# Gated cross attention and switch-head attention on one core: the last batch's scores ahead of an output projection, and the copies of the head sums split over two engines

**Profiler page.** One profiled execution on the slowest core, in us unless ns is written; L12 is line 12 of the kernel. 1 busy time (PEld: TensorE's weight loads), 2 busy tenths in 40 slices (PEclk: granted clock), 3 DMA queues, 4 the chain that ended last, 5 costly groups with the idle time before them and its releaser, 6 DMA issues. The chain is left out here.

```text
span 1236.3 us, 42159 instructions
## 1 busy us (share of the span) xinstructions
PE 1181.6 (96%) x16696; PEld 951.6 (77%) x16696; DVE 891.2 (72%) x2556; ACT 621.5 (50%) x1513; POOL 547.7 (44%) x821
## 2 busy tenths in 40 slices
PE   5799999999999999999879999999999999999975
PEld 4577777777777777777658888888888888888864
DVE  3577777777777777777666778777877877787752
ACT  3466666666666666666434444444444444444431
POOL 3476777777677777767610222122122212221210
PEclk9899999999999999999999999999999999999997
DMA  8898999788888778877316576666666665666663
GB/s 236 197 202 195 215 193 200 177 184 184 180 187 182 178 177 188 179 175 159 88 29 137 144 156 151 156 148 149 150 154 149 154 155 140 158 147 158 150 140 78
DMA packets 263011, 200.32 MB, mean 162 GB/s; under 512 B 195934, under 2 KB 243872, under 8 KB 258720
## 3 DMA queue, kind: packets, MB, share of 16 engines
q1 hardware_dynamic: 262816, 197.64, 71.1%
HBM read 125.49 MB, written 72.11 MB: 160 GB/s over the span
## 5 line engine op out<-in xcount | busy, mean ns | idle before, releaser
L899 POOL TENSOR_SCALAR shifted<-raw,neg_max 112x375 f32<-112x375 f32 x512 | 326.1, 645 | 164.9 <-DVE neg_max L781 121.1
L781 DVE CUSTOM_DVE_ANT_0 raw<-bank_s,maskb 112x375 f32<-112x375 f32 x512 | 266.6, 544 | 103.2 <-issue 88.1
L686 ACT ACTIVATE probsT<-bank_t 128x512 f32<-128x512 f32 (+3 forms) x512 | 189.2, 459 | 104.6 <-PE bank_t L460 104.6
L447 PE MATMUL bank_s<-K_stack,Q_stack 128*112 128x375 bf16 x512 | 151.1, 336 | 4.9 <-DVE neg_max L781 4.6
L460 PEld LDWEIGHTS bank_t<-ident,shifted 48*128 48x128 f32 (+1 forms) x3072 | 105.5, 139 | 28.0 <-issue 24.3
L203 POOL TENSOR_SCALAR var_eps<-moments 112x1 f32<-112x1 f32 x32 | 7.1, 223 | 261.1 <-DVE moments L199 260.9
L460 PE MATMUL bank_t<-ident,shifted 48*128 48x48 f32 (+1 forms) x3072 | 122.6, 226 | 0.2 <-issue 0.2
L1164 PE MATMUL bank_ab<-xnT,wq2T 128*128 128x224 f32 x512 | 109.5, 357 | 0.8 <-ACT qT L1365 0.6
L1164 PE MATMUL bank_ab<-xnT,wk2T 128*128 128x224 f32 x512 | 109.5, 357 | 0.0
L1476 DVE TENSOR_REDUCE max<-bank_s 112x4 f32<-112x448 f32 x128 | 78.8, 615 | 40.5 <-PE bank_s L1213 40.5
L1509 DVE COPY uT<-bank_g 64x192 f32<-64x192 f32 (+1 forms) x128 | 49.8, 389 | 80.6 <-PE bank_g L1263 79.3
(11 more groups left out here) (148 smaller groups left out, 2189.9 us busy)
## 6 DMA issues: line engine op xcount, KB each, us to landing
K_stack<-k_dram SPq DMA_DIRECT2D x64, 562.5 KB, 7.8
k_dram<-k_parts SPq DMA_DIRECT2D x32, 562.5 KB, 4.3
att_dram<-att_q SPq DMA_DIRECT2D x31, 511.0 KB, 3.3
att_th<-att_dram SPq DMA_DIRECT2D x31, 511.0 KB, 4.4
v_dram<-mv SPq DMA_DIRECT2D x32, 455.0 KB, 6.6
v<-v_dram SPq DMA_DIRECT2D x32, 455.0 KB, 4.5
K_stack<-k_dram SPq DMA_DIRECT2D x32, 375.0 KB, 9.3
Q_stack<-q_dram SPq DMA_DIRECT2D x64, 168.0 KB, 9.2
```

The source lines that it names most:

```text
L447: nc.tensor.matmul(bank_s[h % 2][0:S, 0:S2], Q_stack[:, p, h, :], K_stack[:, p, h, :], start=True, stop=True).then_inc(scores_ready, 1)
L686: act.activation(probsT[:, g % 2, first_u:end, lo:hi], bank_t[0:KP, bank, column:column + (end - first_u) * (hi - lo)].rearrange("p (u q) ...
L781: dve.tensor_tensor_reduce(raw[:, g % 2, j, :], bank_s[h % 2][0:S, 0:S2], c.maskb[:, :], -1.0, -LEAST, ALU.add, ALU.min, neg_max[:, g % 2, ...
L899: pool.tensor_scalar(shifted[:, g % 2, j, 0:S2], raw[:, g % 2, j, :], -1.0, neg_max[:, g % 2, j:j + 1], ALU.mult, ALU.add).then_inc(shift_ ...
```

**Starting point.**

| | before |
|---|---|
| time, median of 3 | 1240.68 us |
| profiled execution | 1238.06 us |
| its span | 1236.3 us |
| busy TensorE matmul | 96% |
| busy VectorE | 72% |
| busy ScalarE | 50% |
| busy GpSimd | 44% |

**Task.**

```python
# x: 32 batches x 112 tokens x 256; 16 heads of 64, 8 experts, the best 2 picked per token and head
def _L0_ffn_ref(x, Wq, Wk, Wv, Ws, Wd, Wo):
    scale = DH ** (-0.5)
    q = jnp.einsum('btc,hdc->bhtd', x, Wq)
    k = jnp.einsum('btc,hdc->bhtd', x, Wk)
    gate_v = jnp.einsum('btc,hec->bthe', x, Ws)
    w, sel = jax.lax.top_k(gate_v, K)
    mix_v = jnp.einsum('bthk,bthke->bthe', jax.nn.sigmoid(w), jax.nn.one_hot(sel, E, dtype=x.dtype))
    proj_v = jnp.einsum('btc,edc->bted', x, Wv)
    v = jnp.einsum('bthe,bted->bhtd', mix_v, proj_v)
    probs = jax.nn.softmax(jnp.einsum('bhid,bhjd->bhij', q * scale, k), axis=-1)
    attn = jnp.einsum('bhij,bhjd->bihd', probs, v)
    gate_o = jnp.einsum('btc,hec->bthe', x, Wd)
    _, sel_o = jax.lax.top_k(gate_o, K)
    mask_o = jax.nn.one_hot(sel_o, E, dtype=x.dtype).sum(axis=3)
    return jnp.einsum('bthe,bthd,efd->bthf', mask_o, attn, Wo).sum(axis=2)

x = x + jnp.tanh(g_xattn[0]) * _L0_xattn_ref(ctx_1024, ctx_1024, _layernorm(x), mask, ...)   # first stage, not touched
x = x + jnp.tanh(g_ffn[0]) * _L0_ffn_ref(_layernorm(x), ...)                                 # second stage
```

**Change tried.**

`copy_sums`, four copies by VectorE, becomes `copy_lower_sums` on VectorE and `copy_upper_sums` on ScalarE, two copies each; `u_copied` counts both. On ScalarE they stand behind `copy_attention(b, 1)` and ahead of `copy_gates(b + 3)`. In the pass of batch 30, `turn(31, 0)` and `scores(31, 1)` follow `sum_heads(29)` and stand ahead of `output(29)`, with `exps(31, 0)` and the shifts of the second half moved likewise; the remainder of batch 30's weighing goes ahead of `sum_heads(29)`. In the last batch seven of the eight heads of `weigh(31, 0)` wait for the first half's exponentials alone.

```diff
--- before.py
+++ after.py
@@ -1046,6 +1046,9 @@
                 return [(bank_t[:, 1, TAIL_AT:TAIL_AT + W], 0, W)]
             return [(bank_g[:, 1, m * W:PSUM_BANK], 0, FITS), (bank_t[:, 1, TAIL_AT + W:TAIL_AT + 2 * W - FITS], FITS, W)]
 
+        def summed(row, tokens):
+            return bank_g[row:row + D, 0, 0:tokens * X].rearrange("p (t a m) -> p a m t", a=2, m=X // 2)
+
         def wait(eng, sem, n):
             if n > 0:
                 eng.wait_ge(sem, n)
@@ -1191,7 +1194,7 @@
             def mix_values(b):
                 p, i = b % 2, b // 2
                 pe.wait_ge(pm_loaded[p], 16 * i + 16)
-                wait(pe, u_copied, b - 2)
+                wait(pe, u_copied, 2 * (b - 2))
                 wait(pe, att_copied, ATT_BATCH * (b - 1))
                 wait(pe, mv_copied, 2 * b)
                 pe.wait_ge(mix_bd_done, b + 1)
@@ -1231,8 +1234,11 @@
                     pe.wait_ge(v_loaded[p], 16 * i + 16)
                 pe.wait_ge(mv_copied, 2 * min(b + 2, B))
                 wait(pe, att_copied, ATT_BATCH * b)
-                pe.wait_ge(exp_done, 2 * (2 * b + 1) + 2)
+                final = b + 1 == B
+                pe.wait_ge(exp_done, 4 * b + (2 if final and half == 0 else 4))
                 for m in range(2 * G):
+                    if final and half == 0 and m + 1 == 2 * G:
+                        pe.wait_ge(exp_done, 4 * b + 4)
                     last = weigh_head(b, half, m, weighed(half, m)[0])
                 if half == 0:
                     last.then_inc(pv_done, 1)
@@ -1265,7 +1271,7 @@
                 last.then_inc(u_ready, 1)
 
             def output(b):
-                pe.wait_ge(u_copied, b + 1)
+                pe.wait_ge(u_copied, 2 * b + 2)
                 for m in range(X // 2):
                     last = nc.tensor.matmul(bank_ab[0:S, 1, 0:E], uT[:, m, :], c.wo2T[:, m, :], start=(m == 0), stop=(m == X // 2 - 1))
                 last.then_inc(y_ready, 1)
@@ -1290,10 +1296,11 @@
             for b in range(B):
                 if 0 < b < B - 1:
                     mix_values(b + 1)
-                turn(b, 0)
-                if b == 0:
-                    fill(-1, 3)
-                scores(b, 1)
+                if b + 1 < B:
+                    turn(b, 0)
+                    if b == 0:
+                        fill(-1, 3)
+                    scores(b, 1)
                 fill(b, 0)
                 if b + 2 < B:
                     if b == 0:
@@ -1310,12 +1317,15 @@
                 fill(b, 2)
                 weigh(b, 0)
                 weigh(b, 1)
-                if b + 1 == B:
+                if b + 2 >= B:
                     weigh_rest(b)
                 if b > 0:
                     sum_heads(b - 1)
-                if b + 1 < B:
+                if b + 2 < B:
                     weigh_rest(b)
+                elif b + 2 == B:
+                    turn(b + 1, 0)
+                    scores(b + 1, 1)
                 if b + 3 < B:
                     if b + 4 < B:
                         pe.wait_ge(xt_copied, b + 5)
@@ -1399,6 +1409,13 @@
                 act.activation(att_q[:, b % 4, first:first + 7, 0:W], bank_g[0:S, half, 0:7 * W].rearrange("s (m w) -> s m w", w=W), ACT.Copy).then_inc(att_copied, 1)
                 for src, at, end in weighed(half, 2 * G - 1):
                     act.activation(att_q[:, b % 4, first + 7, at:end], src[0:S, :], ACT.Copy).then_inc(att_copied, 1)
+
+            def copy_upper_sums(b):
+                wait(act, y_ready, b)
+                act.wait_ge(u_ready, b + 1)
+                for a in range(2):
+                    last = act.activation(uT[D * a:D * a + D, :, 8 * U_LOW:S], summed(D, S - 8 * U_LOW)[:, a, :, :], ACT.Copy)
+                last.then_inc(u_copied, 1)
 
             negated_exp(0)
             copy_gates(1)
@@ -1419,7 +1436,8 @@
             for b in range(B):
                 if 0 < b < B - 1:
                     copy_mixed(b + 1)
-                exps(b, 0)
+                if b + 1 < B:
+                    exps(b, 0)
                 if b == 0:
                     copy_fill(-1, 3)
                 if b + 2 < B:
@@ -1434,9 +1452,14 @@
                 copy_fill(b, 2)
                 copy_attention(b, 0)
                 copy_attention(b, 1)
+                if b > 0:
+                    copy_upper_sums(b - 1)
+                if b + 2 == B:
+                    exps(b + 1, 0)
                 if b + 3 < B:
                     copy_gates(b + 3)
                 copy_fill(b, 3)
+            copy_upper_sums(B - 1)
 
         @block.vector
         def _(dve):
@@ -1499,14 +1522,11 @@
                 dve.tensor_tensor(pick_bd[:, groups, :, :], pick_s[:, groups, :].unsqueeze(2).to_broadcast(size),
                                   c.tok8[:, :].unsqueeze(1).unsqueeze(3).to_broadcast(size), ALU.mult).then_inc(last_pick, 1)
 
-            def copy_sums(b):
-                p, i = b % 2, b // 2
+            def copy_lower_sums(b):
                 wait(dve, y_ready, b)
                 dve.wait_ge(u_ready, b + 1)
-                for row, first, end in ((0, 0, 8 * U_LOW), (D, 8 * U_LOW, S)):
-                    sums = bank_g[row:row + D, 0, 0:(end - first) * X].rearrange("p (t a m) -> p a m t", a=2, m=X // 2)
-                    for a in range(2):
-                        last = dve.tensor_copy(uT[D * a:D * a + D, :, first:end], sums[:, a, :, :])
+                for a in range(2):
+                    last = dve.tensor_copy(uT[D * a:D * a + D, :, 0:8 * U_LOW], summed(0, 8 * U_LOW)[:, a, :, :])
                 last.then_inc(u_copied, 1)
 
             def residual(b):
@@ -1532,8 +1552,9 @@
             for b in range(B):
                 if b + 2 < B:
                     select_second(b + 2)
-                shift(b, 2)
-                shift(b, 3)
+                if b + 1 < B:
+                    shift(b, 2)
+                    shift(b, 3)
                 if b + 4 < B:
                     o.moments_of(dve, c.X[0:S, b + 4, :], b + 4)
                 if b + 2 < B:
@@ -1546,7 +1567,10 @@
                     shift(b + 1, 0)
                     shift(b + 1, 1)
                 if b > 0:
-                    copy_sums(b - 1)
+                    copy_lower_sums(b - 1)
+                if b + 2 == B:
+                    shift(b + 1, 2)
+                    shift(b + 1, 3)
                 if b + 3 < B:
                     select_first(b + 3)
                 if b + 1 == B:
@@ -1554,7 +1578,7 @@
                 if b > 0:
                     residual(b - 1)
             pick_last(1)
-            copy_sums(B - 1)
+            copy_lower_sums(B - 1)
             residual(B - 1)
 
         @block.gpsimd
```

**After the run.** The kernel needs nearly the same time, 0.49% less.

The change took 5.5 us: 1240.97 us before, 1235.48 us after (medians of 15 runs each). The ratio is 0.9951, 95% interval 0.9937 to 0.9964, that is about 6.1 us less (4.5 to 7.8). The profiled execution of the changed kernel took 1235.98 us, its span is 1234.2 us; that of the kernel before had a span of 1236.3 us. The two spans differ by only 2.1 us, and the passes in the middle show why a span can't be used here.

The account below looks back on a forecast made before the run. TensorE was taken to bound the second stage until the last batches, then one serial chain through all engines. Terms of 3.3 + 1.1 + 0.8 = 5.2 us off 1240.7 us gave 1235.5 us, range 1232.8 to 1238.3.

Parts of the forecast that it names:

- What bounds the kernel: Second stage until the last batches: TensorE, busy 428.47 of 430 us, bounds it; freeing VectorE gives about nothing in thirty batches.
- the 0.7 expected: Each earlier batch: ScalarE's two added copies take about 0.7 us together, priced by its copy of 256 elements, 0.38 us.
- The copy of the gates: Earlier batches: ScalarE's gate copy ends near 1083.15 instead of 1082.75, still ahead of the projection; counted as nothing.
- First term: Last batch: turning and scores start about 3.4 us earlier, the projection behind them costs nothing; 3.3 us off the chain.
- Second term: Last batch's weighing: seven of eight first heads skip the 1.17 us wait for second-half exponentials; some 1.1 us go.
- Third term: Very last four copies: 1.59 us on one engine become about 0.8 us, two and two side by side; 0.8 us less.
- some 1 us either way: At the end: the granted clock and the landing times of the two transfers may eat part of the gain.

**Why the prediction was right in the total and wrong in one of its terms.**

The forecast was 1235.5 us, a gain of 5.2 us made of three terms; the measured time is 1235.48 us, the gain 5.5 us by the medians and 4.5 to 7.8 us by the interval. **The main cause** is the new order in TensorE's list: the last batch's first turning and second scores no longer stand behind the projection of batch 29. With that order alone the kernel ran at a ratio to before of 0.9973 (0.9955 to 0.9992), 3.4 us less, and its end, from batch 29's weighing to the last residual, fell from 48.13 to 43.43 us. With the copies split alone the ratio was 1.0006 (0.9987 to 1.0025). With order and split copies, but without the early weighing, it was 0.9948 (0.9930 to 0.9967), so once the order is new the copies and what comes with them seem to be worth something as well; the intervals overlap.

Where the time went is read from the two traces. The end is 4.98 us shorter (43.15 us, and 41.74 in a second profile). Only 0.43 us of that (1.75 in the second) lie ahead of batch 30's sums, which began 31.12 us after batch 29's weighing before and 30.69 after. The other 4.55 us (17.01 us from those sums to the end before, 12.46 after) are mostly three things: TensorE no longer waits 1.78 us for the last batch's first picks, it waits 0.75 us less for the copies of each of the last two batches, and the last projection takes 1.7 us less; against them the sums of batch 30 took 0.8 us more.

**What bounds the kernel: right.** The prediction held that freeing VectorE in the thirty passes before gives nothing, as TensorE was busy 428.47 of 430 us. Five passes took 89.26 us before and 89.27 after, although VectorE's four copies of 1.59 us had become two of 0.85. ScalarE's two new copies took 0.67 us against the 0.7 expected. The copy of the gates began 0.41 us later in its pass, as the prediction had worked out, and the projection behind it no later than before.

**First term, 3.3 us for the order: right as far as the last batch's scores.** The change takes the last batch's first turning and second scores out from behind the projection of batch 29, and the prediction held that this projection then costs nothing. It did: with the change TensorE had finished it and waited another 0.66 us for VectorE before the second turning. With the order alone the last batch's second turning came 22.43 us after batch 29's weighing in place of 25.94, which is 3.5 us; 2.1 us of them reached batch 30's sums. With the split copies as well it was 21.2 and 21.7 us in two profiles of the change, 4.2 to 4.75 us less; in the first of them TensorE also had its full clock in batch 30's weighing, 1.01 us for 28 matmuls against 1.66 to 1.78 in the other seven profiles, and that part is scatter.

**Second term, 1.1 us for the early weighing: wrong.** The change lets seven of the last batch's first eight heads be weighed before the second half's exponentials are done. The prediction said that this wait of 1.17 us goes and that the store, the load and the picks behind the weighing "simply move forward", and the time with them. The store did: it began 3.97 us after the second turning, and 4.85 with that one condition undone. But with it undone TensorE still stood idle for 4.53 us between that weighing and batch 30's sums, and the end was 42.56 us long against 43.15 and 41.74. The time agrees (ratio 0.9948, against 0.9951 for the whole change), though its interval of 0.9930 to 0.9967 can't tell 1.1 us. The failed step is the assumption that the last batch's chain still sets the end once it is 4 us shorter. The chain is then that of batch 30: its attention goes out to DRAM and comes back, GpSimd makes its picks, TensorE sums and projects, and VectorE adds its residual ahead of the last batch's second picks. Before the change batch 30's sums began directly behind the last weighing, at 1216.50 us; after it TensorE waited 6.38 us for them (4.53 in a second profile). With three of the four steps of batch 30's projection left out, the stretch from the landing of batch 30's load to the end fell to 13.21 us, against 14.48 to 15.14 in the four profiles with all four steps: batch 30 does set it. The time fell too, from 1233.02 to 1230.5 us, but there the intervals overlap. Batch 30's load did not move forward with the rest: it had landed 26.98 us after batch 29's weighing before, and 28.01 and 26.70 us in two profiles of the change. The profile before had the sign of this: GpSimd's last pick for batch 30 began at 1213.22 and took 1.73 us, so it was done at 1214.95, and the sums began at 1216.50. That is a slack of 1.55 us against an advance of 4 us and more of the last batch's second turning.

**Third term, 0.8 us for the last copies: right, and short of what came with it.** The four copies of 1.59 us became 0.67 and 0.85 us side by side, and TensorE's wait fell from 1.85 to 1.10 us. Now that batch 30 sets the end, the same 0.75 us are gained at its copies too, which the sum did not count. The two engines read different halves of the partitions of one PSUM bank. The Trainium skill, "PSUM — Partial Sum Buffer", section "PSUM bank collisions raise a hardware error", says that two engines may access one bank at once if they are in different quadrants of its partitions; the trace agrees: at 1228.48 us the two engines' copies run at once, and they take the same 0.85 and 0.67 us as in the middle of the stage, where ScalarE's start some 0.8 us later. What the prediction had in no term is the clock: the last projection took 1.95 us in all five profiles that have the new order and the split copies together, and 3.65 before, 3.56 with the split alone, 3.21 with the order alone. For the same eight matmuls that is a further 1.7 us.

So the sum held by luck: a term that gave nothing (1.1 us), and the longer waits for batch 30, were made up by a second set of shorter copies and by a clock that the prediction had only named as a risk, with the landing times, of "some 1 us either way". The clock gave 1.7 us at the last projection alone, and batch 30's store and load together took 11.24 and 9.08 us in place of 7.91. A total that fits does not confirm its terms.

**The landing times: a relation seen, its cause and its worth open.** In the changed kernels the load of the last batch's values and batch 30's store are issued closer together than before, since the store comes sooner (16.8 and 17.6 us after batch 29's weighing, in place of 19.1) and the load doesn't (16.4 and 16.1, in place of 16.2). By the traces, the closer they are, the longer batch 30's store and load take together, with one exception (the order alone): 2.86 us apart 7.91 us (before), 1.79 apart 8.20 (only the copies split), 1.58 apart 8.63 (batch 30's projection cut), 1.51 apart 9.08 (the change, second profile), 1.27 apart 8.31 (only the order changed), 0.81 apart 10.17 (the change without the early weighing), 0.40 apart 11.24 (the change). With the last batch's values neither stored nor loaded they took 7.60 us and the end was 39.70 us long. The Trainium skill, "DMA: Bandwidth & Descriptors", section "Queues, rings and completion order", says that descriptors issued on one engine's queue are consumed in ring order on each DMA engine; the traces agree in so far as the store alone took 3.69 us at 2.86 us behind the load and 5.53 and 6.00 us at 0.40 and 0.81. Each distance was measured once, and the kernel without these transfers ran at a ratio of 0.9948 (0.9930 to 0.9965), like the whole change, so what this costs in time stays open.

**What to carry to other kernels.**

When a serial end is shortened, look up how much slack the chain beside it has, here the exchange of the batch before: of the 4 us and more by which the last batch came forward, only 0.43 and 1.75 us arrived at the sums of the batch before, whose slack had been 1.55 us, and a further trick in the first chain (the early weighing) moved nothing behind them. Copies spread over two engines paid here only where TensorE waited for them: two places at the end, and none of the passes before. And measure a local change between two points of the same trace: the total scattered by more here than a whole term was worth, while five passes agreed within 0.03 us in six of the eight profiles (89.26 to 89.28 us; 89.48 in the other two).

**What the runs showed of the hardware that was not expected.**

TensorE's clock at the end went with how closely its work stood, as far as these traces show; no run changed the spacing alone. In this table of the changed kernel's end TensorE works at the granted clock 0.50 (1.2 GHz) behind the long wait, and at 1.00 (2.4 GHz) after it was busy for 3.95 of 4 us (the column PEclk is the granted clock):

```profile
1206.00:1210.00 4.00, 3.34 (x45) 2.59 (x40) 3.27 (x7) 1.27 (x3) 0.00 (x0) 1.00 0.69 235
1210.00:1214.00 4.00, 2.51 (x75) 2.21 (x70) 0.00 (x0) 2.37 (x7) 0.00 (x0) 1.00 0.64 135
1214.00:1218.00 4.00, 0.00 (x0) 0.00 (x0) 0.24 (x1) 0.00 (x0) 1.21 (x2) 0.72 0.55 160
1218.00:1222.00 4.00, 1.94 (x28) 1.78 (x28) 0.90 (x3) 0.65 (x2) 0.91 (x1) 0.50 0.60 131
1222.00:1226.00 4.00, 3.95 (x11) 2.61 (x12) 1.16 (x4) 0.00 (x0) 0.00 (x0) 0.50 0.00 0
1226.00:1230.00 4.00, 2.29 (x31) 1.99 (x30) 2.08 (x6) 0.65 (x2) 0.00 (x0) 1.00 0.10 29
```

Stretches of the end of the kernel before:

```profile
1208.00:1212.00 4.00, 1.40 (x32) 1.09 (x28) 2.40 (x4) 0.94 (x2) 0.00 (x0) 1.00 0.70 158
1212.00:1216.00 4.00, 2.86 (x54) 2.89 (x56) 0.24 (x1) 1.64 (x4) 2.12 (x2) 0.60 0.02 5
...
1220.00:1224.00 4.00, 3.12 (x8) 1.76 (x6) 0.33 (x2) 0.00 (x0) 0.00 (x0) 0.62 0.69 173
1224.00:1228.00 4.00, 2.55 (x28) 2.28 (x28) 2.15 (x6) 0.00 (x0) 0.00 (x0) 0.80 0.11 31
1228.00:1232.00 4.00, 2.18 (x5) 1.69 (x6) 1.55 (x4) 0.00 (x0) 0.00 (x0) 0.50 0.00 0
```

Before, TensorE was busy 1.40 of 4 us ahead of the last weighing and then made its first 28 matmuls in 1.76 us; after, with 3.34 of 4 us ahead of it, in 1.03. The last projection took 3.65 us at 0.50 and 1.95 at 1.00. Before, the clock had risen behind batch 30's projection too, but fell again ahead of the last one. Between these two projections TensorE's longest idle stretch was 1.10 us in the five profiles where the last one took 1.95 us, and 1.85, 1.85 and 3.43 us in the other three (before, order alone, split copies alone). The long wait for batch 30 had a price: its sums ran at half clock, 1.94 us in place of 1.15. That it also closed the idle stretches behind it, and so kept the clock up for the last batch, is likely but not tested. The Trainium skill, "TensorE: Matmul & The Clock Gate", section "Part 1: The HAM clock gate", says that the slow clock is the default and that activity lifts it; the trace agrees, the 3.95 busy us standing right ahead of the rise.
